# Positions read from PSUM, a quarter of the key one-hots moved to VectorE, and identity products before the gather

### Which function is being tuned?

```python
q_logits  = einsum('bnd,gd->bgn', x, w_qr)          # g = 4 routes
q_top,  q_idx  = top_k(q_logits, 128)               # 128 query rows for each route
kv_top, kv_idx = top_k(kv_logits, 64)               # 64 key rows for each route
queries, key_values = x[bidx, q_idx], x[bidx, kv_idx]
q, k, v = queries @ w_q, *split(key_values @ w_kv)  # v scaled by sigmoid(kv_top), null k and v added
o = softmax(q k^T / 8) v @ w_out * sigmoid(q_top)
summed, counts = zeros.at[q_idx].add(o), zeros.at[q_idx].add(1)
out = where(counts > 0, summed / counts, null_token)
```

### What was edited?

Three things change, all in the routed stage.

- VectorE's query one-hots take the places straight from PSUM (`turned`, bank 5, bfloat16). The copy `posT` is still made ahead of them, for GpSimd and for line 762.
- Tiles 3, 7, 11 and 15 get their key one-hots from VectorE, by one comparison behind the query one-hot, also from PSUM. GpSimd and ScalarE make the other twelve (`KEYS_BY_ACT`); TensorE waits for `Sk` only there.
- Seven identity products are issued on TensorE into bank 4 between the small products of line 1585 and the transposes of the places.

```diff
+KEYS_BY_ACT = [t for t in range(NT) if t % 4 != 3]
+keys_by_act = lambda t: sum(n < t for n in KEYS_BY_ACT)
...
-                for t in range(NT):
-                    if t >= 8:
-                        pool.wait_ge(*at("Sk", i, t - 7))
+                for m, t in enumerate(KEYS_BY_ACT):
+                    if m >= 8:
+                        pool.wait_ge(*at("Sk", i, m - 7))
                     j, r = spot(t)
-                    nc.gpsimd.tensor_tensor(KD[:, t % 8], iota1[:, 0:NK].unsqueeze(1).broadcast_to([P, G, NK]),
+                    nc.gpsimd.tensor_tensor(KD[:, m % 8], iota1[:, 0:NK].unsqueeze(1).broadcast_to([P, G, NK]),
                                             posT[:, j, r + G:r + 2 * G].unsqueeze(2).broadcast_to([P, G, NK]),
                                             ALU.subtract).then_inc(sem("kdiff", i), 1)
...
-                nc.vector.tensor_copy(posT, ps[:, 5, 0:P].bitcast(BF16).rearrange("p (j r) -> p j r", j=2)
-                                      ).then_inc(sem("posTs", i), 1)
+                turned = ps[:, 5, 0:P].bitcast(BF16).rearrange("p (j r) -> p j r", j=2)
+                nc.vector.tensor_copy(posT, turned).then_inc(sem("posTs", i), 1)
...
-                    nc.vector.tensor_tensor(
+                    ins = nc.vector.tensor_tensor(
                         S[:, t // TB, t % TB, 0:G * NQ].rearrange("p (g s) -> p g s", g=G),
                         iota1.unsqueeze(1).broadcast_to([P, G, NQ]),
-                        posT[:, j, r:r + G].unsqueeze(2).broadcast_to([P, G, NQ]), ALU.is_equal
-                        ).then_inc(sem("S", i), 1)
+                        turned[:, j, r:r + G].unsqueeze(2).broadcast_to([P, G, NQ]), ALU.is_equal)
+                    if t not in KEYS_BY_ACT:
+                        ins = nc.vector.tensor_tensor(
+                            S[:, t // TB, t % TB, G * NQ:].rearrange("p (g s) -> p g s", g=G),
+                            iota1[:, 0:NK].unsqueeze(1).broadcast_to([P, G, NK]),
+                            turned[:, j, r + G:r + 2 * G].unsqueeze(2).broadcast_to([P, G, NK]), ALU.is_equal)
+                    ins.then_inc(sem("S", i), 1)
...
-                for t in range(NT):
-                    act.wait_ge(*at("kdiff", i, t + 1))
-                    nc.scalar.activation(KD[:, t % 8], KD[:, t % 8], ACT.Abs).then_inc(sem("kabs", i), 1)
-                    if t:
-                        keys_one_hot(t - 1)
-                keys_one_hot(NT - 1)
+                for m in range(len(KEYS_BY_ACT)):
+                    act.wait_ge(*at("kdiff", i, m + 1))
+                    nc.scalar.activation(KD[:, m % 8], KD[:, m % 8], ACT.Abs).then_inc(sem("kabs", i), 1)
+                    if m:
+                        keys_one_hot(m - 1)
+                keys_one_hot(len(KEYS_BY_ACT) - 1)
...
                 mm(ps[:, 5, SEG + 2:SEG + 4], before, sm[:, 4:6], start=True, stop=True).then_inc(sem("posT", i), 1)
+                keep_busy(4, 7)
                 pe.wait_ge(*at("pos", i, 2))
...
                         pe.wait_ge(*at("S", i, t + 1))
-                        pe.wait_ge(*at("Sk", i, t + 1))
+                        if t in KEYS_BY_ACT:
+                            pe.wait_ge(*at("Sk", i, keys_by_act(t) + 1))
```

More of the change, by code:

```diff
@@ L121 @@
                 prob=G * B, PTp=G * B, PT=G * B, oTp=G * B, oT=G * B, outp=G * B, O=G * B, scat=NT, shares=1, nulls=2, nullk=B,
-                xn_high=2 * NC, xn_parts=NC, posTs=1, kdiff=NT, kabs=NT, Sk=NT, sig=2, kzero=1,
+                xn_high=2 * NC, xn_parts=NC, posTs=1, kdiff=len(KEYS_BY_ACT), kabs=len(KEYS_BY_ACT), Sk=len(KEYS_BY_ACT), sig=2, kzero=1,
                 nullv_in=16),
@@ L1286, in ffn, with keys_one_hot @@
                                          ACT.Copy)
-                def keys_one_hot(t):
-                    act.wait_ge(*at("kabs", i, t + 1))
-                    nc.scalar.activation(S[:, t // TB, t % TB, G * NQ:], KD[:, t % 8].rearrange("p g s -> p (g s)"),
+                def keys_one_hot(m):
+                    t = KEYS_BY_ACT[m]
+                    act.wait_ge(*at("kabs", i, m + 1))
+                    nc.scalar.activation(S[:, t // TB, t % TB, G * NQ:], KD[:, m % 8].rearrange("p g s -> p (g s)"),
                                          ACT.Relu, scale=-1.0, bias=warm[:, 0:1]).then_inc(sem("Sk", i), 1)
-                for t in range(NT):
-                    act.wait_ge(*at("kdiff", i, t + 1))
-                    nc.scalar.activation(KD[:, t % 8], KD[:, t % 8], ACT.Abs).then_inc(sem("kabs", i), 1)
-                    if t:
-                        keys_one_hot(t - 1)
-                keys_one_hot(NT - 1)
+                for m in range(len(KEYS_BY_ACT)):
[4 more added lines that the diff above has]
+                keys_one_hot(len(KEYS_BY_ACT) - 1)
                 for b in range(B):
```

### What did one profiled run look like?

One profiled execution on the slowest core, in us unless ns is written; L12 is line 12 of the kernel. 1 busy time (PEld: TensorE's weight loads), 2 busy tenths in 40 slices (PEclk: granted clock), 3 DMA queues, 4 the chain that ended last, 5 costly groups with the idle time before them and its releaser, 6 DMA issues.

```text
span 884.5 us, 13419 instructions
## 1 busy us (share of the span) xinstructions
PE 671.1 (76%) x4694; PEld 499.8 (57%) x4694; DVE 485.9 (55%) x1449; ACT 438.0 (50%) x835; POOL 332.6 (38%) x393
## 2 busy tenths in 40 slices
PE   4389798379999993287996498988649657988980
PEld 2266785122222242266896487878537646877880
DVE  7878748931111129877748144445457843454563
ACT  6374324579999978264316333334324642333440
POOL 1390322213223323371303545655340073655443
PEclk8589999769999998599998599999859878999996
DMA  9100000567000000000002745556220056655554
GB/s 340 47 0 1 1 1 1 185 237 248 2 1 1 1 1 4 0 1 1 1 1 54 243 147 175 171 181 195 83 76 1 2 149 214 200 157 159 185 151 151
DMA packets 35687, 83.36 MB, mean 94 GB/s; under 512 B 5024, under 2 KB 19872, under 8 KB 35104
## 3 DMA queue, kind: packets, MB, share of 16 engines
q1 hardware_dynamic: 30496, 71.87, 25.0%
q0 software_dynamic: 5120, 10.58, 4.0%
HBM read 65.62 MB, written 16.81 MB: 93 GB/s over the span
## 4 chain that ended last, share of the span: by engine, by line
PE 55%; DVE 21%; ACT 10%; issue 8%; DMA 3%; POOL 1%; another core or an unknown queue 0%; SPq 0%; DVEq 0%; ACTq 0%
PE ps L1921 17%; PE ps L1932 7%; PE ps L1833 6%; PE ps L1602 3%; PE ps L1728 3%; ACT arena L1414 3%; PE ps L1816 3%; DVE arena L708 2%; PE ps L1700 2%; DVE arena L706 2%; PE ps L1709 1%; ACT Xn L1239 1%; DVE stats L613 1%; DVE arena L785 1%; DMA arena<-xs,wq 1%
## 5 line engine op out<-in xcount | busy, mean ns | idle before, releaser
L1921 PE MATMUL ps<-arena 128*128 128x256 f32 (+1 forms) x768 | 163.7, 367 | 34.3 <-issue 31.1
L1921 PEld LDWEIGHTS ps<-arena 128*128 128x128 f32 x768 | 134.5, 204 | 54.2 <-issue 34.6
L1469 ACT ACTIVATE arena<-ps,arena 128x256 f32<-128x256 f32 (+1 forms) x192 | 83.6, 439 | 164.2 <-issue 71.0
L958 DVE SCALAR_TENSOR_TENSOR arena<-ps,arena 128x256 f32<-128x256 f32 (+1 forms) x192 | 83.5, 438 | 124.3 <-ACT arena L1469 101.3
L1414 ACT ACTIVATE arena<-ps 128x1024 f32<-128x1024 f32 (+2 forms) x160 | 135.7, 955 | 3.4 <-PE ps L1816 2.2
L586 POOL DMA_INDIRECT yd<-arena,wq x80 | 78.8, 985 | 110.6 <-DVE arena L980 96.5
L550 POOL DMA_INDIRECT arena<-xs,wq x80 | 77.8, 972 | 31.2 <-issue 21.0
L1833 PE MATMUL ps<-arena 128*32 128x512 f32 (+3 forms) x768 | 82.7, 502 | 2.7 <-DVE arena L1191 1.6
L538 POOL TENSOR_SCALAR_AFFINE_SELECT arena<-arena 128x512 f32<-128x512 f32 x64 | 40.8, 637 | 111.0 <-ACT arena L1414 111.0
L1932 PE MATMUL ps<-arena 128*128 128x128 f32 x640 | 79.5, 275 | 2.0 <-DVE arena L980 2.0
L1932 PEld LDWEIGHTS ps<-arena 128*128 128x128 f32 x640 | 75.2, 192 | 2.5 <-issue 2.4
(11 more groups left out here) (295 smaller groups left out, 1272.0 us busy)
## 6 DMA issues: line engine op xcount, KB each, us to landing
arena<-in_wall SPq DMA_DIRECT2D x48, 836.0 KB
arena<-scr_q SPq DMA_DIRECT2D x8, 512.0 KB, 6.6
arena<-scr_k SPq DMA_DIRECT2D x8, 512.0 KB, 8.3
arena<-yd SPq DMA_DIRECT2D x8, 512.0 KB, 5.4
xs<-Xn SPq DMA_DIRECT2D x8, 260.0 KB, 5.0
scr_q<-arena SPq DMA_DIRECT2D x4, 384.0 KB, 4.1
scr_k<-arena SPq DMA_DIRECT2D x4, 384.0 KB, 3.9
arena<-xs,wq POOLq DMA_INDIRECT x80
```

What stands on the lines that cost most here:

```text
L958: nc.vector.scalar_tensor_tensor(out=hT[:, j % 2, f, 0:rows], in0=ps[:, 3 + k % 3, 0:rows], scalar=raw[:, slot, EW_BB + f:EW_BB + f + 1], ...
L1469: nc.scalar.activation(sl[:, k % 3, 0:rows], ps[:, k % 3, 0:rows], ACT.Silu, bias=raw[:, slot, EW_BA + f:EW_BA + f + 1]).then_inc(sem("sil ...
L1921: ins = mm(ps[:, bank, 0:rows], raw[:, slot, w + P * f:w + P * (f + 1)], xTt[:, j % 2, 0:rows], start=True, stop=True)
```

### How long did it take before?

| | |
|---|---|
| time, median of 3 runs | 843.47 us (840.96 to 845.89) |
| profiled execution, its span | 884.5 us; no other time of it is recorded |
| mean granted TensorE clock in it | 0.885 of full |
| PE busy | 671.1 us (76%) |
| PEld busy | 499.8 us (57%) |
| VectorE busy | 485.9 us (55%) |
| ScalarE busy | 438.0 us (50%) |
| GpSimd busy | 332.6 us (38%) |
| chain that ended last, by engine | PE 55%, DVE 21%, ACT 10%, issue 8%, DMA 3%, POOL 1% |
| matmuls of the gather (line 1602) in that chain | 3% |

### Did it help?

Run time went down by 1.2%.

The kernel after takes 833.15 us (median of 4 runs, 831.38 to 835.14) against 843.40 us before (4 runs, 840.96 to 845.89): ratio 0.988, 95% interval 0.985 to 0.991. That is 10.25 us less; 9.4 were forecast.

A forecast was written before the change was run, and what follows sets the result against it. No one engine was taken to bound the kernel; in two routed stages four engines feed one another. Savings of 4.0 to 4.5 us cold or 5.2 warm, taken as 4.7, gave 9.4 off 843.47: 834.1 us, range 831 to 839.5.

The forecast's parts named there:

- The two engines held each other up: One-hots in the routed stages: a PSUM operand frees VectorE and GpSimd, making VectorE's path 5.20 us shorter per stage.
- the rival: One-hots: VectorE and GpSimd still hold each other up, series 16.0 us against 15.9, kernel 842.8 us; chance 0.10.
- surcharge: VectorE's twenty one-hots: a PSUM operand costs 0.08 us extra each, a stage saves 3.6 us, kernel 836.3 us; chance 0.05.
- half rate: VectorE's one-hots: repeated bfloat16 PSUM operand read at half rate, 4.2 us lost per stage, kernel 851.8 us; chance 0.04.
- GpSimd and ScalarE: Key one-hots: twelve differences 0.70 us apart, ScalarE 0.82 us a tile, so the gather starts at 44.62 us.
- cold case: Gather starts at half clock for 3.45 to 4.7 us, ends at 57.4 to 57.9; a stage saves 4.0 to 4.5 us.
- Identity products: TensorE before the transposes: fourteen records take 3.0 us, fit a 3.59 us idle time, but do not secure a warm gather.
- warm case: Gather at full clock throughout, ending at 55.8 us; a stage then saves 5.2 us.
- Two paths and the smaller saving: Behind the gather: a stage saves the smaller of VectorE's path, 5.20 us, and TensorE's path, 4.0 to 6.0 us.
- the term for what comes back behind the gather: After the query projections: TensorE's 0.61 us wait for VectorE at 70.06, added to TensorE's saving in each stage.
- cap of 5.2 us for a warm stage: With a gather at full clock, VectorE's path, 5.20 us shorter, limits the stage's saving below TensorE's 6.0 us.
- clock case: Gather: TensorE at half clock for six to nine tiles, a stage saves 2.6 or 0.9 us; 836 to 839 us, chance 0.20.

The follow-up runs named there:

- PSUM alone: Kernel before with only the query one-hots reading the places from PSUM; all sixteen key one-hots stay on GpSimd and ScalarE, no identity products: 833.41 us, ratio 0.988.
- GpSimd late: Kernel after, with GpSimd's two long operations begun only after VectorE's first reciprocal of the sigmoids: 831.36 us, ratio 0.985 to before.
- after again: Kernel after, unchanged, run and profiled a second time: 831.54 us, ratio 0.986 to before.
- late GpSimd in before: Kernel before, with GpSimd's two long operations begun only after VectorE's first reciprocal of the sigmoids: 839.24 us, ratio 0.997.
- products in gap: Kernel after plus six more identity products on TensorE between the transposes of the places and the gather: 830.69 us, ratio 0.985 to before.
- before again: Kernel before, unchanged, profiled a second time: 844.38 us against 844.08, ratio 1.0006.

### Why was the prediction right?

*The two engines held each other up.* Right: with one operand from PSUM 680 ns instead of 1096, with it back in SBUF 942 in the mean, and the series 15.99 us, where 16.0 was worked out for the rival. The series was put at 11.12 us and took 10.90, the flags gave their 0.4 us. The rivals of a surcharge and of half rate are out: 680 ns from PSUM against 691 undisturbed in SBUF, and sixteen in 9.57 us in PSUM alone, which is 0.60 us apart. The Trainium skill's larger fixed cost for PSUM ("VectorE: DVE Perf Modes", the TRN2 errata) does not show in this operation.

*GpSimd and ScalarE.* Both were put too slow, without harm. GpSimd's differences came 0.575 us apart instead of 0.70, and ScalarE's two operations every 0.705 us instead of 0.82. The gather therefore started 2.23 us after the first one-hot, not 2.46.

*The gather.* The cold case was worked out as an end at 57.4 to 57.9, that is 15.2 to 15.7 us after the first one-hot; it was 15.9 and 16.0, and 15.1 to 16.4 over the profiles with the same code ahead of it. The half-clock stretch was up to 5.2 us long in after and 5.9 in GpSimd late, where 3.45 to 4.7 was assumed.

*Identity products.* Right that they fit (3.33 us for fourteen records, 3.0 forecast) and do not secure a warm gather. The step that gave them half the weight of a warm case was too kind: in four stages of after and after again the gather began at half clock three times and fell to it in its first microsecond the fourth time. Taking them out changed nothing.

*Two paths and the smaller saving.* TensorE's path was the last, as the cold case said, and the four-element operation did not wait. Before, it stood in the chain that ended last:

```profile
65.97 1.77 DVE arena L776
```

But the term for what comes back behind the gather was mis-sized: it was put at 0.61 us, the idle time in the earlier trace rows, and was 1.0 us in the second stage and 3.0 in the first (tails of 80.3 and 78.3 to 78.5 before, 77.4 after). In the first stage TensorE was also at half clock in the projections behind that wait, which the prediction did not look for. The late GpSimd in before shows this part by itself: 3.6 us timed, 4.9 in the two stages of the profiles. So of 10.2 us, 6.3 are the earlier end of the gathers, where the cold case had 6.7 to 7.7, and 3.9 the shorter tails, where it had 1.2. The prediction had 4.0 to 4.5 for a cold stage, 8.0 to 9.0 for two, and came to 9.4 through a mean with a warm case that did not come. That 834.1 us lies within 1 us of 833.15 is therefore partly luck: a gather gain put too high and a warm case that did not come made up for most of a tail put too low. The cap of 5.2 us for a warm stage can be looked at in products in gap, where VectorE's path is last: its stages are 6.7 and 3.4 us shorter than in before again, about 5 in the mean.

*Range.* The forecast rests on 884.5 and on 843.47 us alike; the routed stages took the same in both profiles of before (99.4 us, 97.6 and 97.4), so taking over the 9.4 us was sound. The upper end, 839.5, was called the end of the clock case, but nine cold tiles in both stages (0.9 us saved in each) would have given 841.7.

What stays open: when exactly the clock rises or falls, which moves a stage by about 1 us between executions of the same code, and how a short wait leads to half clock later.

### What carries over to other kernels?

When VectorE and GpSimd both work from SBUF with two operands, look at the shortest instruction of the group beside the median (here 691 and 1096 ns): the difference is what they do to each other, and one operand taken from PSUM removes it on both engines. A long GpSimd operation that nobody needs soon can hold up a tiny VectorE operation on the chain; start it later. Products that should warm TensorE belong directly ahead of the work, without an idle time between them and it: here six placed so did more than seven placed ahead of the idle time.

### What did the runs show of the hardware?

- A VectorE operation on four elements in SBUF lasted 0.16 us alone and up to 3.42 us when it was issued during a GpSimd addition, and ended at most 0.04 us after the addition each time.
- Fourteen records of identity products (3.3 us) left TensorE at half clock in both stages of after and the first of after again, and brought it to full clock for 3.4 us in the second; thirteen products around the transposes, with gaps of some 0.4 us, brought it to full clock before the gather in five of six stages and 0.5 us into it in the sixth.
- Once at full clock, TensorE fell to half in the middle of projections where its rows show it busy all the time (2.00 of 2.00 us at 72 to 76 us in before again), after waits of 0.6 and 0.3 us at 70 to 71 us. Its busy time in a stretch did not tell its clock there.
- GpSimd's subtraction of two repeated operands took 614 ns for 256 elements, its addition of two plain ones 726 ns (line 532, before).
- Sixteen VectorE comparisons of 512 elements took 15.9 us beside sixteen GpSimd subtractions with all operands in SBUF, 9.57 us with one of VectorE's from PSUM (PSUM alone); the GpSimd ones fell from 1061 to 615 ns.
